# Eight banks dealt anew between VectorE's maxima and ScalarE's exponentials

### What does this kernel compute?

```python
scores = jnp.einsum('bhqd,bhkd->bhqk', q, k)
r = _pos_emb(S)
rel = jnp.einsum('bhqd,ld->bhql', q + u[None, :, None, :], r)
scores = (scores + _rel_shift(rel, S, S)) * HEAD_DIM ** (-0.5)
mask = jnp.arange(S)[None, :] > jnp.arange(S)[:, None]
scores = jnp.where(mask[None, None], NEG, scores)
p = jax.nn.softmax(scores, axis=-1)
ctx = jnp.einsum('bhqk,bhkd->bhqd', p, v).transpose(0, 2, 1, 3).reshape(B, S, D_MODEL)
...
for l in range(N_LAYER):
    xn = _ln(h, ln1_w[l], ln1_b[l])
    a = _attn(xn, Wq[l], bq[l], Wk[l], bk[l], Wv[l], bv[l], Wo[l], bo[l], u_bias[l])
    h = h + a
    fn = _ln(h, ln2_w[l], ln2_b[l])
    ff = jax.nn.gelu(fn @ W1[l].T + b1[l], approximate=False) @ W2[l].T + b2[l]
    h = h + ff
```

### What does the change do?

ScalarE gets three single banks and VectorE two pairs. A maximum item now covers both halves of the heads: one reduction reads both banks of its pair, except in the masked chunk of the last layer, where each half keeps an instruction of its own. A group of scores is now of one half: two of them are still computed together by TensorE, into two banks, and each has an exponential of its own. The other products (projections, contexts, feed-forward, experts) take one bank of ScalarE's three, or the first bank of one of VectorE's pairs.

```diff
 def unit_groups(k, u):
 
     per = min(HM, BANK // span(k, u)[1])
-    return [list(range(m, m + per)) for m in range(0, HM, per)]
+    return [(half, list(range(m, m + per))) for m in range(0, HM, per) for half in range(HALVES)]
 
 
 def max_items(k):
...
         for k0 in range(0, keys, BANK):
             n = min(BANK, keys - k0)
             per = min(HM, BANK // n)
-            items += [(i, k0, n, half, list(range(m, m + per))) for m in range(0, HM, per) for half in range(HALVES)]
+            items += [(i, k0, n, list(range(m, m + per))) for m in range(0, HM, per)]
     return items
 
 
...
         edges = np.cumsum(weight) / weight.sum()
         items = max_items(k)
         for i in range(len(items)):
-            at = int(np.searchsorted(edges, (i // 2 * 2 + 1) / len(items)))
+            at = int(np.searchsorted(edges, (i + 0.5) / len(items)))
             plan[window[min(at, len(window) - 1)]].append((q, i))
     return plan
 
...
 
 
 
-ACT_PAIRS, DVE_BANKS = 2, 3
+ACT_BANKS, DVE_PAIRS = 3, 2
 DVE_READS = {("a", "scale"), ("a", "swap"), ("d", "out"), ("d", "down"), "max", "top", "context", "down", "logits"}
 ACT_NO, DVE_NO = {}, {}
 for _x in [x for k in range(STEPS) for x in step_order(k)]:
...
         def bank(name):
             return ctx.enter_context(nc.psum_tensor(name, [P, BANK], F32))
 
-        act_pairs = [ctx.enter_context(nc.psum_tensor(f"act_pair{i}", [P, HALVES, BANK], F32)) for i in range(ACT_PAIRS)]
-        dve_banks = [bank(f"dve_bank{i}") for i in range(DVE_BANKS)]
-        bank_pv = [bank(f"bank_pv{i}") for i in range(8 - HALVES * ACT_PAIRS - DVE_BANKS)]
+        act_banks = [bank(f"act_bank{i}") for i in range(ACT_BANKS)]
+        dve_pairs = [ctx.enter_context(nc.psum_tensor(f"dve_pair{i}", [P, HALVES, BANK], F32)) for i in range(DVE_PAIRS)]
+        bank_pv = [bank(f"bank_pv{i}") for i in range(8 - ACT_BANKS - HALVES * DVE_PAIRS)]
 
         x_in = [sem(f"x_in{b}") for b in range(NB)]
         const_in, table_in, late_in = sem("const_in"), sem("table_in"), sem("late_in")
...
 
         def bank_of(*use):
 
-            return act_pairs[ACT_NO[use] % ACT_PAIRS][:, 0, :] if use in ACT_NO else dve_banks[DVE_NO[use] % DVE_BANKS]
+            return act_banks[ACT_NO[use] % ACT_BANKS] if use in ACT_NO else pair_of(*use)[:, 0, :]
 
         def pair_of(*use):
-            return act_pairs[ACT_NO[use] % ACT_PAIRS]
+            return dve_pairs[DVE_NO[use] % DVE_PAIRS]
 
         def free_bank(pe, *use):
 
-            if use in ACT_NO and ACT_NO[use] >= ACT_PAIRS:
-                pe.wait_ge(act_took, ACT_NO[use] - ACT_PAIRS + 1)
-            if use in DVE_NO and DVE_NO[use] >= DVE_BANKS:
-                pe.wait_ge(dve_took, DVE_NO[use] - DVE_BANKS + 1)
+            if use in ACT_NO and ACT_NO[use] >= ACT_BANKS:
+                pe.wait_ge(act_took, ACT_NO[use] - ACT_BANKS + 1)
+            if use in DVE_NO and DVE_NO[use] >= DVE_PAIRS:
+                pe.wait_ge(dve_took, DVE_NO[use] - DVE_PAIRS + 1)
 
         def ready_of(*use):
 
...
 
         def pe_max(pe, q, i):
             k, s = QUADS[q]
-            qt, k0, n, half, heads = max_items(k)[i]
-            if half:
-                return
-            par, outs = layer_of(k) % 2, [bank_of("max", q, i + half) for half in range(HALVES)]
+            qt, k0, n, heads = max_items(k)[i]
+            par, outs = layer_of(k) % 2, pair_of("max", q, i)
             if q == 0 and i == 0:
                 pe.wait_ge(table_in, N_TABLE)
             if i == 0:
...
                 if STACKS_TO[a]:
                     pe.wait_ge(stack_in, STACKS_TO[a])
             free_bank(pe, "max", q, i)
-            free_bank(pe, "max", q, i + 1)
             diag = k < REGULAR and k0 + n == (tiles_of(k)[qt] + 1) * P
-            mm = [None, None]
             for at, m in enumerate(heads):
                 q0 = q_offset(k, s, m) + qt * P
                 runs = len(key_runs(of_half(0, SHIFT), s, m, k0, n, par))
...
                     for half in range(HALVES):
                         rows_ = of_half(half, SHIFT)
                         lo, hi, cols = key_runs(rows_, s, m, k0, n, par)[r]
-                        mm[half] = nc.tensor.matmul(outs[half][:, at * n + lo:at * n + hi], q_stack[rows_, q0:q0 + P],
-                                                    cols, start=at == r == 0,
-                                                    stop=at == len(heads) - 1 and r == runs - 1 and not diag)
+                        mm = nc.tensor.matmul(outs[:, half, at * n + lo:at * n + hi], q_stack[rows_, q0:q0 + P],
+                                              cols, start=at == r == 0,
+                                              stop=at == len(heads) - 1 and r == runs - 1 and not diag)
             for j in range(2 * diag):
                 for half in range(HALVES):
                     here, lo = of_half(half, P // 2), n - P + j * P // 2
-                    out = outs[half][:, 0:len(heads) * n].rearrange("p (m n) -> p m n", n=n)[:, :, lo:lo + P // 2]
-                    mm[half] = nc.tensor.matmul(out, mask_b[here, j, :], ident64[here, 0:len(heads), :],
-                                                start=False, stop=j == 1)
-            for half in range(HALVES):
-                mm[half].then_inc(dve_ready, 1)
+                    out = outs[:, half, 0:len(heads) * n].rearrange("p (m n) -> p m n", n=n)[:, :, lo:lo + P // 2]
+                    mm = nc.tensor.matmul(out, mask_b[here, j, :], ident64[here, 0:len(heads), :],
+                                          start=False, stop=j == 1)
+            mm.then_inc(dve_ready, 1)
 
         def dve_max(dve, q, i):
             k, s = QUADS[q]
             items = max_items(k)
-            qt, k0, n, half, heads = items[i]
+            qt, k0, n, heads = items[i]
             n_top = G * n_tiles(k)
-            dst = (top2 if k0 else top)[:, q % 2, 0:n_top].rearrange("p (g t) -> p g t", g=G)
+            own = k >= REGULAR and k0 == HALF * slot_of(k)
+            dst = (top2 if k0 else top)[:, q % 2, 0:n_top].rearrange("p (b m t) -> p b m t", b=HALVES, m=HM)
+            got = pair_of("max", q, i)
             wait_product(dve, "max", q, i)
-            if k >= REGULAR and k0 == HALF * slot_of(k):
-                got, g = bank_of("max", q, i), half * HM + heads[0]
-                nc.vector.tensor_tensor_reduce(got[:, 0:n], got[:, 0:n], mask_own[:, slot_of(k), 0:n], 1.0, NEG, ALU.add,
-                                               ALU.max, dst[:, g, qt:qt + 1]).then_inc(dve_took, 1)
+            if own:
+                for half in range(HALVES):
+                    last = nc.vector.tensor_tensor_reduce(got[:, half, 0:n], got[:, half, 0:n],
+                                                          mask_own[:, slot_of(k), 0:n], 1.0, NEG, ALU.add, ALU.max,
+                                                          dst[:, half, heads[0], qt:qt + 1])
+            elif len(heads) == 1:
+                last = nc.vector.reduce_max(dst[:, :, heads[0], qt], got[:, :, 0:n], AX.X)
             else:
-                plain_max(q, i, dst)
+                last = nc.vector.reduce_max(dst[:, :, :, qt],
+                                            got[:, :, 0:HM * n].rearrange("p b (m n) -> p b m n", n=n), AX.X)
+            last.then_inc(dve_took, 1)
             if i == len(items) - 1 and two_chunks(k):
                 wait_taken(dve, "max", q, i)
                 nc.vector.tensor_tensor(top[:, q % 2, 0:n_top], top[:, q % 2, 0:n_top], top2[:, q % 2, 0:n_top],
                                         ALU.max).then_inc(merged, 1)
-
-        def plain_max(q, i, dst):
-            qt, k0, n, half, heads = max_items(QUADS[q][0])[i]
-            nc.vector.reduce_max(dst[:, half * HM + heads[0]:half * HM + heads[0] + len(heads), qt],
-                                 bank_of("max", q, i)[:, 0:len(heads) * n].rearrange("p (g n) -> p g n", n=n), AX.X)\
-              .then_inc(dve_took, 1)
 
         def pe_top(pe, q):
             k, s = QUADS[q]
...
             x, par = key_tiles(k)[u], layer_of(k) % 2
             first, n = span(k, u)
             heads = unit_groups(k, u)[i]
-            out = pair_of("score", k, s, u, i)
+            if heads[0]:
+                return
+            outs = [bank_of("score", k, s, u, i + half) for half in range(HALVES)]
             if u == 0 and i == 0:
                 pe.wait_ge(shift_in, (k * NQ + s + 1) * 32)
-            free_bank(pe, "score", k, s, u, i)
             masked = k >= REGULAR and x >= slot_of(k) * (QT // 2)
-            for at, m in enumerate(heads):
+            mm = [None, None]
+            for half in range(HALVES):
+                free_bank(pe, "score", k, s, u, i + half)
+            for at, m in enumerate(heads[1]):
                 q0 = q_offset(k, s, m) + first
                 for half in range(HALVES):
                     rows_ = of_half(half, ROWS)
```

(29 more changed lines are left out.)

### What did one profiled run look like?

One profiled execution on the slowest core, in us unless ns is written; L12 is line 12 of the kernel. 1 busy time (PEld: TensorE's weight loads), 2 busy tenths in 40 slices (PEclk: granted clock), 3 DMA queues, 4 the chain that ended last, 5 costly groups with the idle time before them and its releaser, 6 DMA issues.

```text
span 743.2 us, 15587 instructions; the slowest of 8 cores (737.2 to 743.2 us)
## 1 busy us (share of the span) xinstructions
PE 546.7 (74%) x5864; PEld 275.9 (37%) x5864; DVE 478.7 (64%) x1295; ACT 424.2 (57%) x596; POOL 147.4 (20%) x392
## 2 busy tenths in 40 slices
PE   0325778888787787978888678887788775488778
PEld 0212323343343443343333334343333242134678
DVE  4546769688767668769767667849874533655241
ACT  0302647765684675765778476575468553158654
POOL 0002313212412413302221332411231210010000
PEclk9855989998998999998999899999799886589898
DMA  8146310200230111203050021022011011000000
GB/s 183 47 109 153 76 34 8 80 30 1 80 79 31 39 41 45 59 21 69 2 157 32 1 80 44 2 79 66 4 42 43 29 30 30 25 2 2 1 5 5
DMA packets 32655, 34.70 MB, mean 47 GB/s; under 512 B 8077, under 2 KB 27318, under 8 KB 32038
## 3 DMA queue, kind: packets, MB, share of 16 engines
q1 hardware_dynamic: 32582, 33.71, 17.2%
HBM read 23.20 MB, written 10.29 MB: 45 GB/s over the span
## 4 chain that ended last, share of the span: by engine, by line
PE 48%; DVE 23%; ACT 9%; issue 9%; DMA 5%; POOL 3%; SPq 2%; ACTq 0%; DVEq 0%; POOLq 0%
DVE top L1044 12%; PE bank_pv L1147 10%; PE dve_bank L1012 8%; PE act_pair L1098 6%; PE dve_bank L907 4%; ACT probs L1122 3%; PE act_pair L912 3%; PE dve_bank L1308 2%; PE act_pair L1302 2%; PE dve_bank L1168 2%; DVE a_centred L582 2%; DMA k_second<-k_scratch 2%; PE dve_bank L1056 2%; DMA k_scratch<-split_k 2%; PE dve_bank L1019 1%
## 5 line engine op out<-in xcount | busy, mean ns | idle before, releaser
L1122 ACT ACTIVATE probs<-act_pair,powers 128x1024 f32<-128x1024 f32 (+2 forms) x288 | 273.1, 970 | 177.0 <-PE act_pair L1098 162.8
L1044 DVE TENSOR_REDUCE top<-dve_bank 128x1 f32<-128x512 f32 (+2 forms) x496 | 292.2, 633 | 87.3 <-PE dve_bank L1012 47.0
L1147 PE MATMUL bank_pv<-probs,values 128*9 128x256 f32 (+2 forms) x2304 | 166.7, 373 | 7.5 <-ACT context_raw L1159 7.0
L1128 POOL TENSOR_SCALAR_AFFINE_SELECT probs<-probs 128x512 f32<-128x512 f32 x96 | 60.8, 634 | 318.9 <-ACT probs L1122 318.9
L1012 PE MATMUL dve_bank<-k_first,q_stack 56*128 56x512 f16 (+3 forms) x416 | 76.3, 379 | 56.4 <-DVE top L1044 28.8
L1098 PE MATMUL act_pair<-q_stack,k_first 58*128 58x256 f16 (+3 forms) x704 | 77.5, 291 | 7.2 <-DMA q_stack<-neg_top 2.5
L1147 PEld LDWEIGHTS bank_pv<-probs,values 128*9 128x9 f32 x2304 | 38.2, 90 | 64.0 <-issue 33.2
L1012 PEld LDWEIGHTS dve_bank<-k_first,q_stack 56*128 56x128 f16 x416 | 23.1, 98 | 79.2 <-DVE top L1044 46.7
L1098 PEld LDWEIGHTS act_pair<-q_stack,k_first 58*128 58x128 f16 x704 | 22.9, 97 | 64.4 <-issue 40.5
L1056 PE MATMUL dve_bank<-shift_ident,top 128*8 128x128 f32 (+2 forms) x88 | 18.2, 291 | 36.1 <-DVE top L1039 22.9
L1019 PE MATMUL dve_bank<-ident,mask_b 64*128 64x64 bf16 (+1 forms) x576 | 39.3, 212 | 0.0
(11 more groups left out here) (154 smaller groups left out, 706.2 us busy)
## 6 DMA issues: line engine op xcount, KB each, us to landing
we<-in_we SPq DMA_DIRECT2D x9, 512.0 KB, 3.4
q_stack<-q_scratch SPq DMA_DIRECT2D x12, 224.0 KB
q_scratch<-split_q SPq DMA_DIRECT2D x9, 256.0 KB, 2.9
k_scratch<-split_k SPq DMA_DIRECT2D x8, 256.0 KB, 3.6
w<-in_wd SPq DMA_DIRECT2D x8, 256.0 KB, 3.9
k_scratch<-split_k SPq DMA_DIRECT2D x16, 128.0 KB, 2.0
q_stack<-q_scratch SPq DMA_DIRECT2D x4, 448.0 KB
q_scratch<-split_q SPq DMA_DIRECT2D x3, 512.0 KB, 3.6
```

The source lines that it names most:

```text
L1044: nc.vector.reduce_max(dst[:, half * HM + heads[0]:half * HM + heads[0] + len(heads), qt], bank_of("max", q, i)[:, 0:len(heads) * n].rearr ...
L1122: nc.scalar.activation(dst, src, ACT.Exp, scale=powers[:, layer_of(k) % 2, 4:5]).then_inc(act_took, 1)
L1128: nc.gpsimd.affine_select(out=tile, in_=tile, compare_op=ALU.is_ge, fill=0.0, base=0, pattern=[[0, G], [1, P]], channel_multiplier=-1).the ...
L1147: last = nc.tensor.matmul(bank_pv[q % len(bank_pv)][32 * g:32 * g + V_COLS, first + lo:first + hi], values[:, par, x, s * G + g, :], probs ...
```

### How long did it take before?

| | before |
|---|---|
| median of 3 runs | 745.74 us (743.24 to 771.72) |
| profiled execution | 744.88 us, span of the slowest core 743.2 us |
| TensorE matmuls | 546.7 us, 74% of the span |
| VectorE | 478.7 us, 64% |
| ScalarE | 424.2 us, 57% |
| GpSimd | 147.4 us, 20% |
| chain that ended last | PE 48%, DVE 23%, ACT 9%, issue 9%, DMA 5% |

### What was predicted before the run?

In the attention steps TensorE, feeding both other engines in program order, was taken to stall on whichever frees its banks late. Minus 22 us for VectorE's maxima and plus 25 us for split exponentials gave plus 3 us: 749 us, between 730 and 770.

### What happened to the run time?

Run time went up by 2.5%.

| | before | after |
|---|---|---|
| median | 745.0 us | 763.09 us (759.01 to 765.85, 4 runs) |
| ratio to before | | 1.0247, 95% interval 1.0205 to 1.0288 |
| profiled execution | 744.88 us, span 743.2 us | 765.08 us, span 763.4 us |
| TensorE, VectorE, ScalarE busy | 546.7, 478.7, 424.2 us | 554.9, 462.5, 472.7 us |

The kernel became slower by 18 us, 2.5%.

The account below looks back on a forecast made before the run.

Parts of the forecast that it names:

- the lost bank: ScalarE's banks would hold one and a half score pairs, so a score waits until the previous one's first half is read.
- The split itself: Attention exponentials: 288 splits at 0.26 us more each would load ScalarE with 75 us, from 424 to about 499 us.
- The plus 25 us: ScalarE's side: a third of the 75 us from split exponentials put on the path, the rest falling into ScalarE's waits.
- The minus 22 us: VectorE's maxima on the path: 10 us from merged reductions and about 12 us of TensorE's waits for them removed.
- The first, 10 us from shorter reductions: VectorE's maxima: 89 us of reductions on the path times 11%, merged ones taking about 1.21 us instead of 1.37 us.
- The second term: TensorE's waits for maxima: the second pair lets the next maximum be written earlier, saving about 12 us on the path.
- the third foreseen: TensorE's waits on VectorE's reductions, 67 us over 105 waits, should lose about a third.
- The way to the slower side: ScalarE pacing everywhere, with 50 us of the 75 us on the path against 22 us gained: 774 us; slower by over 2%, 0.32.

### Why was the prediction wrong about the lost bank?

The forecast was 749 us and most likely no change worth the name; the kernel took 763 us, 2.5% more than before. The range of 730 to 770 us held it, and slower by over 2% had been given 0.32.

**Main cause.** The kernel became slower because ScalarE's products have three banks where they had four. With the exponentials split and VectorE's side left as it was, four single banks for ScalarE took 742.2 us and three took 769.4 us: 27 us for one bank. A score pair fills two banks at once. With three, it waits for the first exponential of the pair issued just before; with four it waits for nothing younger than the pair before that. TensorE's weight loads for scores waited 27.7 us for exponentials with four banks and 86.6 us with three, and in the changed kernel 88.5 us.

**The split itself.** The prediction charged 75 us to ScalarE, 0.26 us for each of 288 splits, and a third of that, 25 us, to the path. With four single banks ScalarE's busy time rose by 39 us, because neighbouring exponentials overlap (two of 0.69 us take 1.25 us in a row), and the time rose by nothing (ratio 0.9981, 0.9947 to 1.0015). In the two pairs of before the split cost 6 us. This is the step that failed: the prediction saw that the banks would hold one and a half pairs, but gave that no price of its own and let the instruction time stand for both. The plus 25 us match the 25 us that ScalarE's side cost against before by luck, for the wrong cause.

**The maxima.** The minus 22 us were two terms. The first, 10 us from shorter reductions, rested on durations of lone instructions. A merged one does take 1.22 us, but four single ones in a row took 2.54 us, 0.62 us for each after the first, so the merge saves about 0.08 us and not 0.16 us. VectorE's busy time fell by 16 us and not 38 us, and with the merge undone, in the banks of the changed kernel, it took 762.1 us, the same. The Trainium skill, "Vector Engine (DVE) Microarchitecture Reference", in its paragraph on rate slope and fixed cost, gives 1.0417 ns per column plus about 75 ns per instruction after queue overlap. An estimate from it is 0.61 us for 512 columns in a row, and this trace agrees with 0.62 us.

The second term, 12 us of waits for maxima, had the direction right: they fell from 67 to 10 us, further than the third foreseen. It was wrong to turn them into time beside ScalarE's term. With ScalarE's bank taken and VectorE's side untouched they had already fallen to 35.5 us, so a good half of the fall came with ScalarE's lost bank and not with VectorE's pairs. VectorE's pairs gave back about 7 us, not 22.

**The sum.** ScalarE's side, the split and the lost bank, cost 25 us (769.4 us against 744.1 us for the kernel before, measured beside it), as forecast in size; VectorE's side returned about 7 us where 22 us were forecast. That term, too large by 15 us, accounts for the 14 us between 749 and 763 us.

**The way to the slower side.** It was named as ScalarE pacing everything, at 774 us. The end was on that side, but ScalarE is idle for 38% of the span; too few buffers, not too little of the engine, raised its exponentials from 3% to 13% of the chain that ended last.

**The clock.** A smaller part of the 27 us is a slower TensorE. These are the slowest cores of the kernels with four and with three single banks for ScalarE, and VectorE's side as before. Each has two stretches with the same matmuls: from the first score matmul to the first masked one of the last layer, that is the three full layers, and from there to the end. A row gives the stretch and its length, the busy time of PE, PEld, DVE, ACT and POOL, then the granted clock. Four banks:

```profile
57.73:579.11 521.38, 412.82 (x4585) 196.17 (x4583) 376.46 (x909) 369.10 (x649) 134.90 (x343) 0.91 0.18 49
579.11:737.00 157.89, 112.35 (x1194) 71.41 (x1190) 69.06 (x251) 88.47 (x228) 11.15 (x44) 0.84 0.05 15
```

Three banks:

```profile
60.76:598.09 537.33, 413.37 (x4584) 199.73 (x4582) 377.85 (x909) 377.85 (x650) 135.93 (x343) 0.91 0.17 48
598.09:767.40 169.31, 121.66 (x1194) 78.39 (x1191) 69.23 (x251) 90.05 (x227) 11.24 (x44) 0.78 0.04 12
```

In the three full layers the lost bank costs 16 us, with TensorE busy for as long as before and at the same granted clock of 0.91 (1 is the level of 2.4 GHz, 0.5 that of 1.2 GHz): these are stalls. In the rest it costs 11 us, and TensorE is busy for 9 us more, at a clock of 0.78 instead of 0.84. The means over the eight cores say the same: 18.6 us more with 2.0 us more of busy TensorE, then 9.5 us more with 6.9 us. So the larger part of the cost is stalls with no change of the clock, and most of the rest goes with a lower clock from the last layer on. Single places can look otherwise: one step of four query tiles took 53.7 us in the kernel before and 59.9 us in the changed one, with TensorE busy for 5.6 us more at 0.80 instead of 0.90. "TensorE: Matmul & The Clock Gate" of the Trainium skill says, in "What's actually happening", that the throttled state is the default and that activity releases it; the lower clock from the last layer on, in the kernel whose TensorE stalls more, goes with that.

### What carries over to other kernels?

Count buffers in units of what the producer writes at once. Where each product fills two banks, four banks let the next product be written while none of the last has been read; with three it starts only when the first half of the last has been read. Here that cost 27 us. Waits of an in-order engine for two consumers are not to be added: more waiting for ScalarE took waits for VectorE from 67.6 to 35.5 us, so a gain on one side is to be read with the other side's change already made. And the saving of a merged instruction is to be taken from the time of several in a row, not from the duration of one.

### What did the runs show of the hardware?

Splitting 288 activations into 576 raised ScalarE's busy time by 39 to 41 us, 0.14 us a split, though a lone 512 column exponential reads 0.69 us and a 1024 column one 1.11 us, 0.26 us apart for two. With three banks, where ScalarE stood 104 to 108 times for scores and not 85 times, it rose by 48 to 50 us. How the banks are held mattered too: with the same split, two pairs took 749.6 us and four single banks 742.2 us.

The slowest core sets the metric, and in the profiled executions it moved further than the others: the mean of the cores rose by 12.3 us (740.0 to 752.3 us) and the slowest by 20.2 us. The eight cores lay between 737.2 and 743.2 us before and between 743.5 and 763.4 us after, and the slow ones had the lowest granted clock. About half of the 16 to 20 us between them arose from the first masked score matmul on, in the last layer and the experts: cores 3 and 6 took 172 us for it at a clock of 0.74, cores 2 and 4 163 and 164 us at 0.84 and 0.83. More stalls alone do not explain such a spread: with three single banks for ScalarE and the old side for VectorE, and as many waits, the cores of one execution lay 9 to 11 us apart, as in the 15 executions of the kernel before measured beside it (7 to 16 us), and in the four of the changed kernel 15 to 24 us. Its cause stays open. Here are the clocks of the cores after:

```profile
core 2: 745.6 us, clock 0.889
core 3: 761.8 us, clock 0.858
core 4: 743.5 us, clock 0.887
core 5: 749.9 us, clock 0.875
core 6: 763.4 us, clock 0.858
```
